# An attention recommender on one core: keys products between out products and scores, and a moved DNN product

## The edit

The order of work is changed in five ways. (1) In second-layer steps of the loop TensorE runs out product, first keys product, scores, then values and second keys, where it ran out product, scores, both keys; ScalarE copies first keys and first values before the exponentials; VectorE adds the out product and makes the low part before it centres. (2) In steps k % 3 = 0 VectorE makes the low part before the normalisation, and ScalarE copies the residual before it makes the high part. (3) The two field copies of a half, both in steps k % 3 = 1 before, are spread over steps k % 3 = 1 and 2. (4) The DNN product, its copy by ScalarE and its waits move from k = 5, before the out product, to k = 0 of the next body, between the two keys products. (5) PAGE_FILL, the number of idle instructions ahead of the loop, is 271 instead of 186.

```diff
--- before.py
+++ after.py
@@ -81,7 +81,7 @@
 
 
     HALVES = (0, 1)
-    PAGE_FILL = 186
+    PAGE_FILL = 271
 
     x_rows = x.rearrange("b f -> (b f)").rearrange("(c n p) -> n c p", c=NG // P, p=P)
     w1_v = W1.rearrange("(f e) h -> e f h", f=F)
@@ -190,6 +190,7 @@
         low_done = layer_sems("low_done")
         keys_done = layer_sems("keys_done")
         keys_copied = layer_sems("keys_copied")
+        keys_half = sem("keys_half")
         values_done = layer_sems("values_done")
         values_half = layer_sems("values_half")
         values_copied = layer_sems("values_copied")
@@ -281,6 +282,10 @@
 
             return [] if k % L or isinstance(i, int) and i >= NI else [NSET // 2 * (k // L) + s for s in range(2)]
 
+        def has_dnn(i):
+
+            return not isinstance(i, int) or 0 <= i - 1 < NI
+
         block = ctx.enter_context(nc.Block())
 
         @block.sync
@@ -365,11 +370,14 @@
 
         @block.tensor
         def _(pe):
-            def out_ready(i, k):
-
+            def operands_ready(i, k):
                 lay, p = at(k)
                 pe.wait_ge(blocks_done[lay], count(i, k, BLOCK_DMAS))
                 pe.wait_ge(values_copied[lay], count(i, k))
+
+            def out_ready(i, k):
+
+                operands_ready(i, k)
 
                 earlier = full_before(i, k)
                 if earlier and (isinstance(i, int) or k % L != 1):
@@ -410,7 +418,6 @@
                 pe.wait_ge(keys_copied[lay], count(i, k))
 
 
-
                 earlier = before(i, k)
                 if earlier and isinstance(i, int):
                     pe.wait_ge(centred_done[at(earlier[1])[0]], count(*earlier))
@@ -429,7 +436,7 @@
                 done = full_before(*back(i, k, 2))
                 pe.wait_ge(att_done[at(done[1])[0]], count(*done))
 
-            def mark_products(i, k):
+            def residual_products(i, k):
 
                 lay, p = at(k)
                 by_quad = inputs[lay][:, p, :, 0:F].rearrange("p (j q) f -> p q j f", q=QB)
@@ -437,6 +444,11 @@
                     last = nc.tensor.matmul(residual_ps[q * Q:(q + 1) * Q, :], mark_w[:, H, :],
                                             by_quad[:, q, :, :], start=True, stop=True)
                 last.then_inc(residual_done, 1)
+
+            def mark_products(i, k):
+
+                lay, p = at(k)
+                by_quad = inputs[lay][:, p, :, 0:F].rearrange("p (j q) f -> p q j f", q=QB)
                 earlier = full_before(i, k)
                 pe.wait_ge(values_copied[at(earlier[1])[0]], count(*earlier))
                 for h in range(H):
@@ -448,8 +460,11 @@
 
             def dnn_product(i):
                 pe.wait_ge(fields_done, times(i, 2, 2))
-                earlier = full_before(i, NP - 1)
-                pe.wait_ge(values_copied[at(earlier[1])[0]], count(*earlier))
+                if there(i + 1, 0):
+                    pe.wait_ge(marks_copied, count(i + 1, 0))
+                else:
+                    earlier = full_before(i + 1, 0)
+                    pe.wait_ge(values_copied[at(earlier[1])[0]], count(*earlier))
                 for m in range(FM):
                     for q in range(QB):
                         f = m * QB + q
@@ -470,15 +485,20 @@
                 lay, p = at(k)
                 if part:
                     pe.wait_ge(values_half[lay], count(i, k))
-                elif k == NP - 1:
-                    pe.wait_ge(dnn_copied, times(i, 2, 2))
-                elif k % L == 1:
+                else:
+
+                    if isinstance(i, int) and lay:
+                        pe.wait_ge(att_done[lay - 1], count(i, k))
+                    elif isinstance(i, int):
+                        pe.wait_ge(e_copied, times(i, 2, p + 1))
+
                     i0, k0 = back(i, k, 1)
-                    if there(i0, k0):
+                    earlier = full_before(i, k)
+                    if k == 1 and has_dnn(i):
+                        pe.wait_ge(dnn_copied, times(i, 2, 0))
+                    elif k % L == 1 and there(i0, k0):
                         pe.wait_ge(marks_copied, count(i0, k0))
-                else:
-                    earlier = full_before(i, k)
-                    if earlier:
+                    elif earlier:
                         pe.wait_ge(values_copied[at(earlier[1])[0]], count(*earlier))
                 for jt in range(part * TV, (part + 1) * TV):
                     last = nc.tensor.matmul(
@@ -505,33 +525,42 @@
                 i3, k3 = back(i, k, L)
 
 
+
                 late = isinstance(i, int) and i == 0
+                first = k % L == 1 and not late
                 if k % L and there(i3, k3) and not late:
                     out_ready(i3, k3)
-                if k % L == 1 and there(i3, k3):
+                if first and there(i3, k3):
                     out_product(i3, k3)
+                if first and there(i, k):
+                    if there(i1, k1):
+                        pe.wait_ge(keys_half, count(i1, k1))
+                    pe.wait_ge(low_done[lay], count(i, k))
+                    keys_product(i, k, 0)
                 if lay == LASTL and there(i, k):
                     residual_ready(i, k)
+                    residual_products(i, k)
                 if there(i1, k1):
                     scores(i1, k1)
                 if lay == LASTL and there(i, k):
                     mark_products(i, k)
                 if turns(i, k):
                     turn_rows(i, k)
-                if k == NP - 1 and there(i, k):
-                    dnn_product(i)
                 if k % L == 2 and there(i3, k3) and not late:
                     out_product(i3, k3)
-                if there(i, k):
+                if there(i, k) and not first:
                     pe.wait_ge(low_done[lay], count(i, k))
                     keys_product(i, k, 0)
+                if k == 0 and has_dnn(i):
+                    dnn_product(i - 1)
+                if there(i, k):
                     if lay != LASTL and not late:
                         values_product(i, k, 0)
                     keys_product(i, k, 1)
                     if late and there(i3, k3):
                         out_ready(i3, k3)
                         out_product(i3, k3)
-                    if late:
+                    if late and lay != LASTL:
                         values_product(i, k, 0)
                     if lay != LASTL:
                         values_product(i, k, 1)
@@ -666,6 +695,10 @@
                 if s % 2:
                     copied.then_inc(fields_done, 1)
 
+            def copy_dnn(i):
+                act.wait_ge(dnn_done, times(i, 1, 1))
+                nc.scalar.copy(h1_part[:, bass.ds(times(i, GS, 0), GS)], dnn_ps).then_inc(dnn_copied, 2)
+
             def copy_keys(i, k, h):
                 lay, p = at(k)
                 act.wait_ge(keys_done[lay], count(i, k, H, h - 1))
@@ -677,6 +710,8 @@
                     keys_ps[:, h, :, 0:HALF])
                 if h == H - 1:
                     copied.then_inc(keys_copied[lay], 1)
+                elif lay == LASTL:
+                    copied.then_inc(keys_half, 1)
 
             def exponentials(i, k):
                 lay, p = at(k)
@@ -705,34 +740,39 @@
                 lay, p = at(k)
                 i1, k1 = back(i, k, 1)
                 i2, k2 = next_step(i, k)
+                late = isinstance(i, int) and i == 0
                 if there(i1, k1) and at(k1)[0] != LASTL:
                     copy_values(i1, k1, 1)
+                if lay == LASTL and there(i, k):
+                    copy_residual(i, k)
                 if there(i2, k2):
                     high_part(i2, k2)
-                if lay == LASTL and there(i, k):
-                    copy_residual(i, k)
-                if k == NP - 1 and there(i, k):
-                    act.wait_ge(dnn_done, times(i, 1, 1))
-                    nc.scalar.copy(h1_part[:, bass.ds(times(i, GS, 0), GS)], dnn_ps).then_inc(dnn_copied, 2)
-                if turns(*back(i, k, 1)):
-                    i0, k0 = back(i, k, 1)
-                    for s in turns(i0, k0):
-                        copy_fields(i0, s)
-
-                if k % L == 1 and there(i, k):
+
+                if k % L:
+                    i0, k0 = back(i, k, k % L)
+                    if turns(i0, k0):
+                        copy_fields(i0, turns(i0, k0)[k % L - 1])
+                first = k % L == 1 and there(i, k) and not late
+
+                if first:
                     copy_keys(i, k, 0)
+                    copy_values(i, k, 0)
                 if there(i1, k1):
                     exponentials(i1, k1)
                 if lay == LASTL and there(i, k):
                     copy_marks(i, k)
                 for n, s in enumerate(turns(i, k)):
                     copy_rows(i, s, n)
-                if k % L != 1 and there(i, k):
+                if there(i, k) and not first:
                     copy_keys(i, k, 0)
+                if k == 0 and has_dnn(i):
```

(19 more changed lines are left out.)

## The program it belongs to

```python
e = emb_table[x + OFFSETS]                       # 2048 x 24 x 128
att = e
for l in range(3):
    Q, K, V = (att @ W[l]).reshape(B, F, 2, 64)  # for Wq, Wk, Wv
    probs = softmax(einsum('bfhd,bghd->bhfg', Q, K))
    att = einsum('bhfg,bghd->bfhd', probs, V).reshape(B, F, E) + att
att_out = att.reshape(B, F * E) @ final_w
h = relu(e.reshape(B, F * E) @ W1 + b1)
h = relu(h @ W2 + b2)
return sigmoid(att_out + sigmoid(h @ W3 + b3))
```

## Where the time went without the edit

| | before |
|---|---|
| median of 3 runs | 1208.46 us |
| profiled execution: its time / its span | 1207.24 us / 1205.4 us |
| TensorE matmul busy | 1155.0 us (96%) |
| TensorE weight load busy | 1058.2 us (88%) |
| VectorE busy | 901.3 us (75%) |
| ScalarE busy | 888.5 us (74%) |
| GpSimd busy | 389.9 us (32%) |
| mean granted TensorE clock | 0.985 of full speed |
| share of TensorE in the chain that ended last | 95% |

### Profiler output for the unedited kernel

The page is one execution under the profiler, slowest core; times in us unless marked ns, Lnnn a source line. Parts: engine busy times, 40 slices in busy tenths (PEclk is TensorE's granted clock), DMA queues, the critical chain, the costliest instruction groups (busy, mean ns, idle before and its releaser), DMA issues.

```text
span 1205.4 us, 64885 instructions
## 1 busy us (share of the span) xinstructions
PE 1155.0 (96%) x28475; PEld 1058.2 (88%) x28475; DVE 901.3 (75%) x1693; ACT 888.5 (74%) x1459; POOL 389.9 (32%) x424
## 2 busy tenths in 40 slices
PE   5689999999999999999999999999999999999986
PEld 5688899999999999999999999999999999999974
DVE  2368778778877777887877788787778778778864
ACT  2567777777787777778778777877877777787743
POOL 6422333432332343243234324323333432341000
PEclk9899999999999999999999999999999999999987
DMA  3111211221121121112112111211211221121110
GB/s 81 50 49 51 63 46 48 59 55 45 52 61 42 50 61 51 49 52 59 44 50 61 48 51 53 59 42 51 61 46 51 56 57 44 52 60 40 32 24 10
DMA packets 42687, 60.67 MB, mean 50 GB/s; under 512 B 18432, under 2 KB 20120, under 8 KB 42652
## 3 DMA queue, kind: packets, MB, share of 16 engines
q1 hardware_dynamic: 30364, 34.96, 11.4%
q0 software_dynamic: 12288, 25.19, 7.9%
HBM read 26.53 MB, written 0.01 MB: 22 GB/s over the span
## 4 chain that ended last, share of the span: by engine, by line
PE 95%; DVE 2%; issue 1%; ACT 1%; DMA 0%; SPq 0%; ACTq 0%
PE keys_ps L464 36%; PE values_ps L484 20%; PE scores_ps L419 15%; PE out_ps L395 12%; PE out_ps L499 4%; PE values_ps L444 3%; PE values_ps L456 2%; PE out_ps L437 2%; DMA b_sb<-in_L_rec_b_dram 0%; DVE low L810 0%; PE keys_ps L551 0%; DVE centred L785 0%; DVE row_max L780 0%; DVE probsT L829 0%; DVE probs L822 0%
## 5 line engine op out<-in xcount | busy, mean ns | idle before, releaser
L351 POOL DMA_INDIRECT rows<-in_L_rec_emb_table_dram,ids_now x384 | 368.8, 960 | 655.7 <-PE out_ps L499 556.6
L675 ACT COPY keys<-keys_ps 128x768 f32<-128x768 f32 x384 | 307.6, 801 | 134.1 <-PE keys_ps L464 133.9
L484 PE MATMUL values_ps<-wv_sb,input 128*128 128x128 f32 x2048 | 277.7, 279 | 1.5 <-ACT values L647 1.4
L484 PEld LDWEIGHTS values_ps<-wv_sb,input 128*128 128x128 f32 x2048 | 262.1, 192 | 12.6 <-ACT values L647 12.5
L464 PE MATMUL keys_ps<-high,mT_high 128*128 128x384 f32 x768 | 230.7, 382 | 13.4 <-DVE low L810 13.4
L780 DVE TENSOR_REDUCE row_max<-scores_ps 128x16 f32<-128x384 f32 x192 | 106.6, 555 | 182.8 <-PE scores_ps L419 182.8
L464 PE MATMUL keys_ps<-high,mT_low 128*128 128x384 f32 x768 | 200.0, 342 | 0.0
L464 PE MATMUL keys_ps<-low,mT_high 128*128 128x384 f32 x768 | 199.6, 342 | 0.0
L419 PE MATMUL scores_ps<-keys,input 128*32 128x48 f32 x12288 | 187.0, 208 | 6.6 <-ACT keys L675 0.6
L419 PEld LDWEIGHTS scores_ps<-keys,input 128*32 128x32 f32 x12288 | 158.0, 109 | 33.8 <-issue 18.9
L810 DVE TENSOR_TENSOR low<-input,high 128x768 fp32r<-128x768 f32 x192 | 178.5, 930 | 3.4 <-ACT high L638 3.4
(11 more groups left out here) (90 smaller groups left out, 900.3 us busy)
## 6 DMA issues: line engine op xcount, KB each, us to landing
blocks<-probsT SPq DMA_DIRECT2D x512, 64.0 KB
rows<-in_L_rec_emb_table_dram,ids_now POOLq DMA_INDIRECT x384
w_sb<-in_L_rec_W_dram SPq DMA_DIRECT2D x1, 384.0 KB
x_int<-in_r_x_dram SPq DMA_DIRECT2D x1, 192.0 KB, 2.7
wq_sb<-in_L_rec_Wq_dram SPq DMA_DIRECT2D x1, 192.0 KB
wk_sb<-in_L_rec_Wk_dram SPq DMA_DIRECT2D x1, 192.0 KB
wv_sb<-in_L_rec_Wv_dram SPq DMA_DIRECT2D x1, 192.0 KB
cst<-consts_dram SPq DMA_DIRECT2D x1, 145.5 KB, 2.5
```

The lines of the kernel that those rows point to most:

```text
L351: nc.gpsimd.indirect_dma_start(out=rows[:, s * GPS + k, :], out_offset=None, in_=emb_table, in_offset=bass.IndirectOffsetOnAxis(ap=ids_now ...
L484: last = nc.tensor.matmul(values_ps[:, (jt % TV) * E:(jt % TV + 1) * E], inputs[lay][:, p, jt * QB:(jt + 1) * QB, :].rearrange("p b f -> p ...
L675: copied = nc.scalar.copy(keys[:, h, :, :].rearrange("p b f -> p (b f)").rearrange("p (c n) -> p c n", c=2), keys_ps[:, h, :, 0:HALF])
```

## On the chip

Change in run time: -0.4%.

| | before | after |
|---|---|---|
| median of 20 runs each | 1208.68 us (1205.82 to 1212.12) | 1204.03 us (1200.25 to 1207.68) |
| ratio, with 95% interval | | 0.996 [0.995, 0.9969] |
| span of the profiled execution | 1205.4 us | 1203.5 us |

A forecast was written before the change was run, and what follows sets the result against it. It took TensorE as the bound where the change acts. Terms of -21, -6, -2, +13 and +6 us gave about -10 us; part was kept back as the supply reading was uncertain, giving 1202 us, range 1184 to 1222 us.

The forecast's parts named there:

- TensorE bounds it: Whole change: TensorE's matmuls are nearly back to back, so only closing short gaps gains and every added switch of form loses.
- Second-layer scores cured, 21 us: Second-layer steps: scores stretched by slow instruction supply after short out-product matmuls; keys between let it catch up, 21 us gained.
- Turned rows earlier, 6 us: Steps k % 3 = 0: copying the residual before the high part starts the turning of rows sooner, about 6 us gained.
- Switches, 13 us in the second layer and 6 us for the DNN product: TensorE: keys between products and scores add switches, 13 us lost; the DNN product between two keys products loses 6 us.
- Earlier values copy and split fields, 2 us: ScalarE: earlier values copy and split field copies mostly fill time off the path, perhaps 2 us gained.
- The early low part has steps to spare: VectorE: low part before the normalisation delays the probabilities by under 1 us, with steps to spare.
- the prediction's 8 us: Second-layer order: the prediction's sum for this part, 21 us of cured scores against 13 us of switches.

## Review

### Why the prediction was right, and which steps of it were not

The prediction said 1202 us, 10 us of gain by its sum with some kept back; measured were 1204.03 us, a ratio of 0.996. The direction and roughly the size held, but in good part by luck. The two largest gains of the sum, 21 us and 6 us, came out as 7 us and nothing, a gain of 10 us that the sum did not hold stood in for them, and about half of the 4.65 us measured goes with a higher granted clock: at the same clock of 0.985 the difference is 2.3 us (1207.8 against 1205.5).

**Main cause.** The gain comes from the residual products, which TensorE now makes ahead of the scores in last-layer steps. In the kernel before these scores start at 791.48, 0.15 us behind the end of ScalarE's copy of the second keys, which they read. Now eight short matmuls, which don't read it, start right behind the values part, and the distance from that part to the step's first matmuls falls from 1.14 to 0.98 us, 64 times. That they fill a wait for the copy is read from these times; what the runs show is the worth of their place. Made alone in the kernel before, this gave 1197.68 us against 1207.84 (ratio 0.9908 [0.9879, 0.9937]); taken out of the changed kernel, it left 1211.91 us (1.0032), which is slower than the kernel before. The rest of the change gives most of it back. Of the loop's distances between starts, 10 us are gained here, 7 us in the second-layer scores and 3.5 us in the keys and values behind them; 12 us and 6 us are lost to added changes between forms of matmul. That leaves about 2.5 us. With the DNN product and the field copies put back the kernel took 1194.76 us (0.9894), a ratio better by 8 us than with them moved.

**TensorE bounds it.** Right: 95% of the chain before and after, and every term of the balance is a distance between its matmuls.

**Second-layer scores cured, 21 us.** Wrong. The prediction held that short matmuls right behind others run dry of instructions, and that keys between them let the supply catch up (it counted twelve keys matmuls; the change puts six there). The excess over 0.82 us was 0.39 + 0.21 us a body and is 0.33 + 0.06 now: 0.21 x 32 = 7 us gained, a third. And following other short matmuls is not enough to cause it: without GpSimd's gathers, and with the old order, the scores take 0.82 us in both halves, and the time falls by 19 us, from 1208.38 to 1189.25. Without the block copies they take 0.96 and 1.01. The gathers run in exactly these steps, in these two stretches of the kernel before (start, us, engine, line, operation, and the idle time ahead):

```profile
620.41 2.41 SPq L319 DMA_DIRECT2D blocks<-probsT  x4
...
621.02 0.89 PE L419 MATMUL scores_ps<-keys,input 128*32 128x48 f32 x64
...
621.90 0.95 POOL L351 DMA_INDIRECT rows<-in_L_rec_emb_table_dram,ids_now  x1 [1.28 <-issue]
...
795.90 0.95 POOL L351 DMA_INDIRECT rows<-in_L_rec_emb_table_dram,ids_now  x1 [0.30 <-issue]
...
796.16 1.15 PE L395 MATMUL out_ps<-blocks,values 64*64 64x48 f32 x64
...
796.64 2.41 SPq L319 DMA_DIRECT2D blocks<-probsT  x4
...
797.15 1.05 POOL L351 DMA_INDIRECT rows<-in_L_rec_emb_table_dram,ids_now  x1 [0.31 <-issue]
...
797.24 1.31 PE L419 MATMUL scores_ps<-keys,input 128*32 128x48 f32 x64
```

In the second stretch the scores' weight loads stop for 257 ns at 797.63, 0.48 us after the gather at 797.15 began (1.05 us long, where most take 0.95). In the first the gather comes 1.28 us after the one before it instead of 0.30 us, behind the scores, and these 64 matmuls, directly behind an out product and with the block copies running, take 0.82 us. So the kernel before agrees with the run without gathers. But a gather beside short matmuls is not enough either: the out product at 796.16 runs beside the gather of 795.90 and takes 1.08 us, as where no gather runs, and in the changed kernel one half's scores take 0.88 us with a gather of 1.7 us beside them all the time.

Nor does the loop fetch instructions: from 200 to 1100 us only the queues of block copies and gathers carry packets, and none carries instructions (packets, MB, share of 16 engines):

```profile
q1 hardware_dynamic: 19670, 26.88, 11.6%
q0 software_dynamic: 9833, 20.14, 8.4%
```

A body of it has 884 matmuls, as many weight loads and 22 other instructions on TensorE, about 1,790. The Trainium skill, "Runtime: NRT & Kernel Launch", section "Instruction fetch mechanics", gives TensorE a buffer of 2048 instructions, refilled by a DMA queue of its own. This trace agrees with a loop that stays in it. So fetching instructions from memory is not what stretched the scores.

**Turned rows earlier, 6 us.** Wrong in its place. The turned rows still take 0.63 us, and scores, residual and marks 1.79 us as before. The prediction took the 0.30 us gap ahead of the turned rows for a wait for ScalarE's copy of the residual. The gap is still 0.30 us, at 790.79, though that copy now ends at 789.99, 0.8 us earlier. The prediction read only ScalarE's new order and overlooked that TensorE's residual products moved ahead of the scores. That other effect is 0.16 x 64, 10 us, and the sum did not hold it.

**Switches, 13 us in the second layer and 6 us for the DNN product.** Right. Keys ahead of scores take 1.24 us instead of 1.15, values behind them 0.91 instead of 0.81: 0.19 x 64 = 12 us. The keys around the DNN product take 2.46 us instead of 2.27: 0.19 x 32 = 6 us. The Trainium skill, "TensorEngine Tiling (Array Packing)", section "Key Properties", says that changing the tiling mode, not merely the tile, drains TensorE; the trace agrees, with 0.09 us more for keys (128 x 128) ahead of scores (128 x 32), 0.10 us more for values behind them, and 0.17 us more for values ahead of the residual products than ahead of keys (0.98 against 0.81).

**Earlier values copy and split fields, 2 us.** About right for the copies: second keys and values of the second-layer steps lost 0.11 us a body, 3.5 us. What the split field copies are worth is not shown: they were taken back only together with the DNN product, and that made the kernel faster.

**The early low part has steps to spare.** The prediction put VectorE's low part ahead of the normalisation at nothing. Wrong, and the largest thing that was missed. In the kernel before it alone costs 46 us (1254.53 against 1208.59, ratio 1.0368). The scores stretch to 1.99 and 1.60 us, VectorE sees their end late, and the exponentials, which stood ahead of the first values copy on ScalarE, carry the delay to TensorE's second values part. The new second-layer order makes this good: values are copied ahead of the exponentials, and scores took 1.15 and 0.88 us, though that they are short for this reason is not shown. With the old order in the changed kernel the time is 1245.3 us (1.0299); with the old order and the late low part it is 1209.17 us (1.0002). New order and early low part together are thus worth 5 us, neither the prediction's 8 us nor nothing. A balance of two traces could not show this pair of large opposite terms. Why moving the low part stretches the scores stays open. It makes the block copies 0.19 us later against them, but with the residual products alone moved ahead those are 0.33 us later, and the scores take 0.92 and 1.30 us.

### What to carry to other kernels

On an engine that is already 96% busy, look at the distance between starts where it changes its form of work, and for short independent work to put into a wait for a copy: one moved group of eight matmuls was worth more than the whole reordering. When a change makes several moves, take each back alone and each alone into the old kernel; two of these moves were worth about 40 us, one each way, and invisible in before against after. When a difference is a few us, compare executions at the same granted clock. And look at what the DMA-issuing engines do before blaming an engine's own neighbours for a gap.

### What the runs showed of the hardware

- GpSimd's indirect gathers can hold up short TensorE matmuls: the 64 second-layer scores took 0.82 us from start to start without gathers, 0.88 to 1.30 us with them, and up to 1.99 us on the mean with the early low part. Whether it is their issue or their transfers is not shown. It does not always happen: 64 out-product matmuls beside a gather kept their 1.08 us. Long keys and values groups in the same stretches kept their times (1.15 and 0.81 us).
- The block copies add to it: 1.21 us with them and 0.96 us without in the same step.
- The end of the stretched scores reaches VectorE late. From the last score's start to the row maximum's start it was 0.24 us at its shortest in the kernel after, 0.84 us on the median in one second-layer step of the kernel before, at most 0.33 us without gathers, and 1.14 and 1.19 us on the median with the early low part. In one such stretch of that kernel the semaphore itself rose 1.56 us after the last score's start. So a wait that starts behind such a stretch is longer than TensorE's own rows tell.
- A change between matmuls of the 128 x 128 and the 128 x 32 form cost 0.09 to 0.17 us here.
- The granted clock is part of the time: the kernel after took 1207.1 us on the mean at 0.984 and 1202.3 us at 0.991.
